# Two half-images side by side on the partitions behind the channel shuffle, in a grouped-convolution and deformable-convolution kernel

### What is the reference?

```python
def _gn(v, G=32, eps=1e-05):            # mean and variance over 16 channels and all pixels
    ...
# first block: 3x3 convolution in 8 groups of 64 channels, then the shuffle
out = lax.conv_general_dilated(x, kernel, (1, 1), [(1, 1), (1, 1)], feature_group_count=8) + bias
out = out.reshape(B, 8, 64, 1024).transpose(0, 1, 3, 2).reshape(B, 512, 32, 32)
...
# second block
out = relu(bn1(conv1x1(x, conv1_w, conv1_b)))       # 512 -> 128 channels
offset = conv3x3(out, off_w, off_b)                 # 128 -> 18
out = deform_conv3x3(out, offset, dconv_w, dconv_b) # bilinear samples at 9 moved taps, 128 -> 128
out = relu(bn3(conv1x1(bn2(out), conv2_w, conv2_b)))# 128 -> 512
...
x = x + L0_conv(_gn(x))
x = x + L1_conv(_gn(x))
```

### What was edited?

x is loaded twice: once as before, by 128 channels (xc, one buffer), and once (xl, three buffers) with pixel half 0 of a 64-channel group on partitions 0 to 63 and pixel half 1 on partitions 64 to 127. The grouped convolution computes the high and the low weights' products one after the other into the same 64 partitions of the bank, for the even group in partitions 0 to 63 and the odd group in 64 to 127, so the sum over the parts is made in the bank: 36 matmuls with 64 output columns in place of 18 with 128, for each pair of groups and pixel half. ScalarE copies one bank for two groups, in permuted order, and the shuffle becomes 4 transposes of 128 x 128 where there were 16 matmuls with 64 columns. The first 1x1 convolution takes two matmuls of 64 input rows for one of 128, the output convolution two of 64 output columns for one of 128; output convolutions of both halves run together, after the whole image is sampled, in slots 9 to 16. The residual sums are made in place in xl and stored from there, and the buffer is loaded again after the store has landed. The statistics of the second normalisation are kept for each of 8 groups on both halves, and combined by another averaging matrix (halves). The tie of the third gather is in both kernels.

```diff
...
-    XBUFS = 4
+    XBUFS = 3
+    CYCLE = 6
...
-        xs = sb("xs", [128, XBUFS, QUADS, PIX], f32)
+        xc = sb("xc", [128, QUADS, PIX], f32)
+        xl = sb("xl", [128, XBUFS, GROUPS, HALF], f32)
         split1 = sb("split1", [128, GROUPS, PLANE], f16)
         wg = sb("wg", [128, GROUPS, TAPS, 2 * GIN], f16)
-        conv_sb = sb("conv_sb", [128, 3, PIX], f32)
+        conv_sb = sb("conv_sb", [128, 2, PIX], f32)
...
-        mid = sb("mid", [128, HALF], f32)
-        res = sb("res", [128, QUADS, HALF], f32)
+        mid = sb("mid", [128, 2, HALF], f32)
+        res = sb("res", [128, 2, HALF], f32)
...
-        CONV_FIRST = {3: (3, 1), 4: (4, 0), 5: (4, 1), 6: (5, 0), 7: (5, 1), 8: (6, 1), 9: (7, 0),
-                      12: (0, 1), 13: (1, 1)}
-        CONV_THEN = {2: (3, 0), 7: (6, 0), 9: (7, 1), 11: (0, 0), 12: (1, 0), 16: (2, 0), 17: (2, 1)}
+                step(t, t % CYCLE, t >= 1, t >= 0, t >= -1, True)
+            with eng.Fori(0, (IMAGES - 4) // CYCLE) as j:
+                for k in range(2, 2 + CYCLE):
+                    step(CYCLE * j + k, k % CYCLE, True, True, True, True)
+            step(IMAGES - 2, (IMAGES - 2) % CYCLE, True, True, True, False)
+            step(IMAGES - 1, (IMAGES - 1) % CYCLE, True, True, False, False)
+            step(IMAGES, IMAGES % CYCLE, True, False, False, False)
+
+
+
+        CONV_FIRST = {3: 7, 4: 8, 5: 9, 6: 10, 7: 11, 8: 13, 9: 14, 12: 1, 13: 3}
+        CONV_THEN = {2: 6, 7: 12, 9: 15, 11: 0, 12: 2, 16: 4, 17: 5}
...
+        OUT_CONV = {9: 0, 10: 1, 11: 2, 12: 3, 13: 4, 14: 5, 15: 6, 16: 7}
+        STORE = {11: 0, 13: 1, 15: 2, 17: 3}
+        RELOAD = {12: 0, 14: 1, 16: 2}
+        RELOAD_LAST = 4
...
+                def load_shuffled(image, buf, q):
+                    for half in (0, 1):
+                        src = x[bass.ds(image, 1), q, :, half * HALF:(half + 1) * HALF]
+                        sp.dma_start(xl[64 * half:64 * half + 64, buf, 2 * q:2 * q + 2, :],
+                                     src.rearrange("a (e c) n -> (a c) e n", e=2)).then_inc(xl_loaded[q], 16)
...
+                        sp.wait_ge(norm1_done, count(3 * QUADS, new, 3 * (q + 1 - QUADS)))
+                        sp.dma_start(xc[:, q, :], x[bass.ds(new, 1), q].rearrange("a p n -> (a p) n"))\
+                          .then_inc(xc_loaded[q], 16)
+                if a1 and not a2:
+                    load_weights()
+                    load_constants()
...
+                    if tail and s in STORE:
+                        q = STORE[s]
+
+                        sp.wait_ge(sum_done, count(GROUPS, t - 1, 2 * q + 2))
+                        if q == 0:
+                            sp.sem_inc(sp_passed, 1)
+                        for half in (0, 1):
+                            dst = out[bass.ds(t - 1, 1), q, :, half * HALF:(half + 1) * HALF]
+                            sp.dma_start(dst.rearrange("a (e c) n -> (a c) e n", e=2),
+                                         xl[64 * half:64 * half + 64, (u - 1) % XBUFS, 2 * q:2 * q + 2, :])\
+                              .then_inc(stored[q], 16)
+                    if a1 and a2 and s in RELOAD:
+                        q = RELOAD[s]
+
+                        if tail:
+                            sp.wait_ge(stored[q], count(32, t - 1, 32))
+                        else:
+                            sp.wait_ge(mid_done, count(2 * QUADS, nxt, 2 * q + 2))
+                        load_shuffled(new, (u + 2) % XBUFS, q)
+                    if a2 and s == RELOAD_LAST:
+                        q = QUADS - 1
+
+                        if isinstance(t, int) and t < 2:
+                            sp.wait_ge(mid_done, count(2 * QUADS, t, 2 * QUADS))
+                        else:
+                            sp.wait_ge(stored[q], count(32, t - 2, 32))
+                        load_shuffled(nxt, (u + 1) % XBUFS, q)
...
-            def relu_out(image, half, q):
-                act.wait_ge(out_done, count(2 * QUADS, image, half * QUADS + q + 1))
-                act.wait_ge(stored[q], count(32, image, 16 * half))
-                nc.scalar.activation(res[:, q, :], out_ps[:, :], ACT.Relu, bias=bn_t[:, 2 + q:3 + q],
-                                     scale=bn_s[:, 2 + q:3 + q]).then_inc(relu_done, 1)
-
-            def conv_to_sbuf(image, g, half):
-                act.wait_ge(conv_done, count(2 * GROUPS, image, 2 * g + half + 1))
-
-                act.wait_ge(shuf_done, count(2 * QUADS, image, 2 * ((g - 3) // 2) + 2 if g >= 3 else 0))
-                nc.scalar.activation(conv_sb[:, g % 3, half * HALF:(half + 1) * HALF], pair_ps[half][:, :],
-                                     ACT.Identity, bias=bias0[:, g:g + 1]).then_inc(conv_out, 1)
+            def relu_out(image, g):
+                act.wait_ge(out_done, count(GROUPS, image, g + 1))
+                act.wait_ge(sum_done, count(GROUPS, image, g - 1))
+                nc.scalar.activation(res[:, g % 2, :], out_ps[:, :], ACT.Relu, bias=bn_t[:, 2 + g:3 + g],
+                                     scale=bn_s[:, 2 + g:3 + g]).then_inc(relu_done, 1)
+
+            def conv_to_sbuf(image, n):
+                q, half, part = n // 4, n // 2 % 2, n % 2
+                if part == 0:
+                    return
+                act.wait_ge(conv_done, count(2 * QUADS, image, 2 * q + half + 1))
+
+                act.wait_ge(shuf_done, count(2 * QUADS, image, 2 * q - 2))
+                by_place = conv_sb[:, q % 2, :].rearrange("p (j h c) -> p c h j", h=2, j=COLS // 2)
+                nc.scalar.activation(by_place[:, half * (GIN // 2):(half + 1) * (GIN // 2)],
+                                     pair_ps[half][:, :].rearrange("p (c h j) -> p c h j", h=2, j=COLS // 2),
+                                     ACT.Identity, bias=bias0[:, q:q + 1]).then_inc(conv_out, 1)
...
-                    w = slice(q * CH, (q + 1) * CH)
-                    nc.scalar.activation(w1_norm[:, w], w1[:, w], ACT.Identity, scale=gs2[:, 3, q:q + 1])\
-                      .then_inc(w1_done, 1)
+                    for g in (2 * q, 2 * q + 1):
+                        w = slice(g * CH, (g + 1) * CH)
+                        op = nc.scalar.activation(w1_norm[:, w], w1[:, w], ACT.Identity, scale=gs2[:, 3, g:g + 1])
+                    op.then_inc(w1_done, 1)
...
-                def add_residual(image, buf, half, q):
-                    dve.wait_ge(relu_done, count(2 * QUADS, image, half * QUADS + q + 1))
-                    nc.vector.tensor_tensor(res[:, q, :], res[:, q, :],
-                                            xs[:, buf, q, half * HALF:(half + 1) * HALF], ALU.add)\
+                def add_residual(image, buf, g):
+                    dve.wait_ge(relu_done, count(GROUPS, image, g + 1))
+                    nc.vector.tensor_tensor(xl[:, buf, g, :], res[:, g % 2, :], xl[:, buf, g, :], ALU.add)\
                       .then_inc(sum_done, 1)
...
-                def add_shuffled(image, buf, q, half):
-                    dve.wait_ge(shuf_done, count(2 * QUADS, image, 2 * q + half + 1))
-                    h = slice(half * HALF, (half + 1) * HALF)
-                    nc.vector.tensor_tensor(xs[:, buf, q, h], shuf_ps[half][:, :], xs[:, buf, q, h], ALU.add)\
+                def add_shuffled(image, buf, q, part):
+                    if part == 0:
+                        dve.wait_ge(xl_loaded[q], count(32, image, 32))
+                    dve.wait_ge(shuf_done, count(2 * QUADS, image, 2 * q + part + 1))
+                    dst = xl[:, buf, 2 * q:2 * q + 2, part * (HALF // 2):(part + 1) * (HALF // 2)]
+                    nc.vector.tensor_tensor(dst, shuf_ps[part].rearrange("p (e n) -> p e n", e=2), dst, ALU.add)\
                       .then_inc(mid_done, 1)
...
-            def out_conv(image, half, q):
-                if q == 0:
-                    pe.wait_ge(d_out, count(2, image, half + 1))
-                pe.wait_ge(relu_done, count(2 * QUADS, image, half * QUADS + q))
-                nc.tensor.matmul(out_ps[:, :], w2[:, q * 128:(q + 1) * 128], mid[:, :], start=True, stop=True)\
-                  .then_inc(out_done, 1)
-
-            def group_conv(image, g, half):
-                pe.wait_ge(w_low, g // 2 + 1)
-                pe.wait_ge(low1_done, count(2 * QUADS, image, g + 1))
-                pe.wait_ge(conv_out, count(2 * GROUPS, image, 2 * g + half - 1))
-                if g == 2:
-                    pe.wait_ge(h_done, count(2, image - 1, half + 1))
+            def out_conv(image, g):
+                if g == 0:
+                    pe.wait_ge(d_out, count(2, image, 2))
+                pe.wait_ge(relu_done, count(GROUPS, image, g))
+                for half in (0, 1):
+                    op = nc.tensor.matmul(out_ps[64 * half:64 * half + 64, :], w2[:, g * GIN:(g + 1) * GIN],
+                                          mid[:, half, :], start=True, stop=True)
+                op.then_inc(out_done, 1)
+
+            def group_conv(image, n):
```

(103 more changed lines are left out.)

134 lines of the change are left out of this document (62 added, 72 removed).

### What does the profiler show before the change?

One profiled execution on the slowest core, in us unless ns is written; L12 is line 12 of the kernel. 1 busy time (PEld: TensorE's weight loads), 2 busy tenths in 40 slices (PEclk: granted clock), 3 DMA queues, 4 the chain that ended last, 5 costly groups with the idle time before them and its releaser, 6 DMA issues.

```text
span 2093.9 us, 32210 instructions
## 1 busy us (share of the span) xinstructions
PE 1759.4 (84%) x10144; PEld 975.4 (47%) x10144; DVE 1398.5 (67%) x3450; ACT 963.4 (46%) x1475; POOL 1201.4 (57%) x1160
## 2 busy tenths in 40 slices
PE   4988898988898898889889888889888889987545
PEld 2545454544545454455545444444454545444322
DVE  5447587575677758577776856758576776757654
ACT  6545454353553545454454545435454544523212
POOL 0036566555665656566566656557555556657673
PEclk9989899998999989999999999889999999999766
DMA  6055657566675756667576666657666566565764
GB/s 194 1 176 161 206 176 245 171 202 208 210 235 162 251 185 215 221 209 231 163 243 197 211 213 202 213 159 227 200 213 223 172 228 195 178 214 182 241 208 147
DMA packets 142937, 412.98 MB, mean 197 GB/s; under 512 B 24614, under 2 KB 25126, under 8 KB 142758
## 3 DMA queue, kind: packets, MB, share of 16 engines
q0 software_dynamic: 92160, 302.06, 48.1%
q1 hardware_dynamic: 50598, 108.71, 14.0%
HBM read 339.37 MB, written 71.30 MB: 196 GB/s over the span
## 4 chain that ended last, share of the span: by engine, by line
PE 41%; DVE 21%; another core or an unknown queue 15%; issue 12%; ACT 6%; POOL 2%; DMA 1%; SPq 1%; ACTq 0%; DVEq 0%; POOLq 0%
PE bank L778 12%; DVE sb_rows L570 8%; PE bank L760 7%; PE bank L792 6%; DVE sb_val L578 5%; PE bank L767 3%; DVE sb_split L611 3%; PE bank L751 3%; PE bank L868 3%; PE bank L846 3%; PE bank L811 2%; POOL sb_rows L335 2%; DVE sb_raw L626 2%; ACT sb_split L409 1%
## 5 line engine op out<-in xcount | busy, mean ns | idle before, releaser
L335 POOL DMA_INDIRECT sb_rows<-table,sb_ridx x1152 | 1197.0, 1039 | 851.9 <-issue 425.6
L778 PE MATMUL bank<-sb_split,sb_wg 128*128 128x512 f16 x2304 | 583.5, 400 | 43.5 <-ACT sb_conv_sb L381 31.5
L570 DVE SCALAR_TENSOR_TENSOR sb_rows<-sb_rows,sb_frac 128x256 f32<-128x256 f32 x1152 | 491.3, 479 | 107.6 <-DMA sb_rows<-table,sb_ridx 82.9
L778 PEld LDWEIGHTS bank<-sb_split,sb_wg 128*128 128x128 f16 x2304 | 225.5, 101 | 356.3 <-issue 127.5
L619 DVE TENSOR_TENSOR sb_xs<-bank,sb_xs 128x512 f32<-128x512 f32 x128 | 88.3, 690 | 416.6 <-remote 309.1
L578 DVE SCALAR_TENSOR_TENSOR sb_val<-sb_rows,sb_frac 128x128 f32<-128x128 f32 x1152 | 328.7, 347 | 54.3 <-PE bank L751 30.7
L792 PE MATMUL bank<-sb_fold_sb,sb_conv_sb 128*64 128x64 f32 x4096 | 291.8, 286 | 83.5 <-issue 69.6
L760 PE MATMUL bank<-sb_valT,sb_wd 128*128 128x512 f32 x576 | 349.0, 690 | 10.7 <-issue 9.6
L363 ACT ACTIVATE sb_valT<-bank 128x512 f32<-128x512 f32 x288 | 171.4, 595 | 362.1 <-remote 199.6
L381 ACT ACTIVATE sb_conv_sb<-bank,sb_bias 128x512 f32<-128x512 f32 x256 | 173.7, 686 | 321.1 <-PE bank L778 188.5
L792 PEld LDWEIGHTS bank<-sb_fold_sb,sb_conv_sb 128*64 128x64 f32 x4096 | 262.6, 206 | 124.2 <-issue 107.3
(11 more groups left out here) (77 smaller groups left out, 1092.4 us busy)
## 6 DMA issues: line engine op xcount, KB each, us to landing
table<-sb_table_sb SPq DMA_DIRECT2D x144, 256.0 KB
sb_xs<-x SPq DMA_DIRECT2D x64, 512.0 KB
out<-sb_res SPq DMA_DIRECT2D x128, 256.0 KB
sb_rows<-table,sb_ridx POOLq DMA_INDIRECT x1152
sb_rows<-w_group SPq DMA_DIRECT2D x8, 288.0 KB, 9.4
sb_wd<-w_def SPq DMA_DIRECT2D x1, 576.0 KB
sb_w<-w_in SPq DMA_DIRECT2D x1, 256.0 KB
sb_w<-w_out SPq DMA_DIRECT2D x1, 256.0 KB
```

The source lines that it names most:

```text
L335: pool.indirect_dma_start(out=rows[:, (c % RING) * PER + i, :], out_offset=None, in_=tables[u % 2], in_offset=bass.IndirectOffsetOnAxis(ap ...
L570: op = nc.vector.scalar_tensor_tensor(r[:, 0:2 * CH], r[:, 2 * CH:4 * CH], frac[:, parity, half * PER + i, k, 0:1], r[:, 0:2 * CH], ALU.mu ...
L778: op = nc.tensor.matmul(pair_ps[half][:, :], wg[:, g, k, :], plane(split1[:, g, :], ky + half * HROWS, kx, HROWS), start=k == 0, stop=k == ...
```

### How fast was the old version?

| | |
|---|---|
| median of 3 runs | 2096.07 us (2092.15 to 2115.77) |
| the profiled execution | 2095.71 us, span 2093.9 us |
| TensorE (PE), matmuls | 1759.4 us busy, 84% |
| TensorE weight loads (PEld) | 975.4 us, 47% |
| VectorE (DVE) | 1398.5 us, 67% |
| ScalarE (ACT) | 963.4 us, 46% |
| GpSimd (POOL) | 1201.4 us, 57% |
| DMA | 412.98 MB, mean 197 GB/s |
| chain that ended last | PE 41%, DVE 21%, unknown 15%, issue 12%, ACT 6% |

### What happened to the run time?

Run time went down by 3.0%.

The changed kernel took 2039.3 us (2027.5 to 2049.5), the kernel before 2094.1 us: a ratio of 0.970, 95% interval 0.965 to 0.975. It is faster, by 55 us and not by 139; the time lies just inside the range given, with the sign as forecast and the size less than half of it.

The account below looks back on a forecast made before the run. TensorE was taken to bound the kernel; 13.4 - 1 = 12.4 us an image, a fourth lost to waits, gave 9.3 x 16 = 149 us, less 10 for the end: 139 us, about 1955 us, range 1880 to 2045.

Parts of the forecast that it names:

- the sign as forecast: Whole kernel: the change makes it faster; chance 0.80 of faster by over 1%, 0.07 within 1%, 0.13 slower.
- what the shuffle saves on TensorE: Shuffle: a part falls from 2.02 to 0.60 us; eight parts an image give 11.4 us.
- The idle time: TensorE ahead of the shuffle: 83.5 us idle, 5.2 us an image, of which 2 us were counted as saved.
- that TensorE bounds the kernel, so that three quarters of its saving become time: Whole image: TensorE busy 110 of 114.9 us; a fourth of 12.4 us lost to waits, leaving 9.3 us an image.
- that the grouped convolution moves at no price: Grouped convolution: twice the matmuls with half the columns; neighbours overlap, so 9 pairs again take about 2.15 us.
- the longer end: End of the run: all output convolutions behind the second half make the last image drain about 10 us later.
- the later load of x: First load of x, issued behind the last store, with x loaded a second time: 1 us an image taken off.
- ScalarE's eight copies: ScalarE's list: loses eight copies of 0.69 us, off the path.
- The way to the other side: 1x1 convolutions: float32 half-array pairs do not overlap, time near 2150 us; chance of slower by over 1% 0.13.

### Why the prediction had the right sign and two and a half times the size

**The main cause.** The kernel gained because the shuffle's 16 matmuls of 64 columns became 4 whole 128 x 128 transposes: with that part alone, the kernel before took 1979.2 us beside 2078.3 us, a ratio of 0.951. That kernel can't be used, since it no longer adds the high and low parts and reads only half the columns of the convolution's copy; the rest of the change is what makes the cheap shuffle correct, and it cost 0.970 - 0.951 = 1.9%, about 40 us. Of the forecast's miss of 84 us one half is this cost; the other is that even the shuffle alone missed the ratio of 1955/2096 = 0.933 that the forecast stood for, by 1.8%. Whether the transposes are cheap because they are fewer, because they fill the array or because they read the copy without stride, no run tells apart.

**Right: what the shuffle saves on TensorE.** The prediction took 2.02 - 0.60 us for each of eight parts, 11.4 us an image, and 2 us of idle time beside them. With the shuffle alone TensorE's busy time fell by 13.4 us an image (107.7 to 94.3), so this term was rather too small than too large. The idle time was not saved: TensorE stood idle for 15.3 us an image before and for 21.2 with the shuffle alone.

**Wrong: that TensorE bounds the kernel, so that three quarters of its saving become time.** It was read from 84% busy and from 114.9 us an image. That length was itself misread: it came from a line that also runs in the short first steps (its first two intervals are 45.5 and 69.2 us); by the gathers an image took 123.0 us, so TensorE stood idle for 15 us of it and not for 5. With the shuffle alone 13.4 us of TensorE became 7.5 us of time, 56%; with the grouped convolution of the changed kernel put back to full-width matmuls, 4.9 us became 1.4. And with one gather of four taken from each chunk (an image has 18 chunks of 512 samples, one for each slot) the kernel before took 1837 us, a ratio of 0.8765, with all its TensorE work, and the changed kernel 1803 us, 0.8665. So a quarter of the gathers was worth more than the cheap shuffle. The "Perfetto Trace Analysis" page of the Trainium skill, under "Identifying the Most-Contended Engine", tells to optimise the engine of highest occupancy first, and warns that matmul busy time does not tell how close TensorE is to its roofline. Here it did not tell either what a saving was worth: 18 gathers less an image, on an engine that was 57% busy, brought 16.7 us, and 13.4 us less of the one that was 84% busy brought 7.5.

**How the two limits mix.** A gather costs GpSimd 0.95 us and 0.30 us to the next, so a chunk of four can't take less than 5.0 us. Worked out from the starts of the gathers, the mean distance in us from one chunk to the next, for images 1 to 13 (shuffle: the kernel before with the cheap shuffle alone):

```
chunk        0    1    2    3    4    5    6    7    8    9   10   11   12   13   14   15   16   17
before     5.0  7.1  6.3  5.9  7.5  6.1  7.2  7.6  7.3  5.3  5.1 10.2  7.0  6.6  5.8  5.7  7.5 10.2
shuffle    5.1  5.2  6.9  6.0  5.9  6.4  5.8  7.1  6.3  5.4  5.6  6.9  8.9  6.1  5.3  6.8  7.8  8.4
after      5.2  6.6  6.0  7.1  5.1  6.5  6.6  7.3  7.3  5.3  6.8  7.0  7.8  6.8  6.2  6.4  7.5  7.4
```

Chunks 0 and 9 stand at the gathers' pace in all three and can give nothing back; with three gathers they took 3.8 to 4.0 us. The chunks of 10.2 us gave most, and some grew (chunk 12). But most chunks lie well above 5.0 us, so this floor is only a part of the answer. The other part that the trace shows is the tie: the third gather of a chunk waits until TensorE has transposed the values of an earlier one. From 300 to 1500 us GpSimd waited for this 196.6 us in the kernel before, 115.3 in the changed kernel and 88.2 with the shuffle alone. TensorE's list holds back the gathers, and the gathers hold back the values that TensorE is to transpose, so each limits the other. That the slack of three chunks is too small to even this out is a reading of the table; no run changed the depth of the ring or the tie.

**Not settled.** If the gathers' floor alone had eaten the saving, the change should be worth more with three gathers a chunk. It was worth less: an image went from 106.3 to 104.0 us, 2.3 us of time for 4.5 us of TensorE, and the time by about 1.1% in place of 3.0%. So why about half of TensorE's saving does not become time stays open. Taking a gather away also did more than shorten GpSimd's list. In the kernel before, TensorE's idle time by "issue" fell from 144 to 45 us in sum over its groups, and its granted clock rose from 0.93 to 0.99 in the stretch from 300 to 1500 us, with 100.3 us busy an image in place of 107.7; and only one gather of a chunk was left behind the tie, where there had been two. How much of the 259 us is GpSimd's pace and how much these, no run tells apart. It is not bandwidth: with 302 MB of gathers cut to 161 MB the changed kernel took 2030.7 us, a ratio of 0.970, and a gather still took 946 ns. The Trainium skill's "DMA: Bandwidth & Descriptors", under "SWDGE vs HWDGE vs iDMA", says that descriptors of DMAs issued from GpSimd are computed by a program on its cores; that a gather takes as long for half the bytes agrees with it. No run changed the number of rows of a gather.

**Wrong: that the grouped convolution moves at no price.** Pairs of half-width matmuls overlap, as forecast: 18 took 2.17 us. But a run of them costs 2.11 us from start to start against 1.98, and with twice the instructions TensorE stood idle by "issue" for 85.8 us ahead of them, 31.3 with full-width matmuls. Putting those back alone took the changed kernel from a ratio of 0.970 to 0.960, about 20 us; the intervals (0.965 to 0.975 and 0.9545 to 0.9655) just touch. The change as a whole lowered TensorE's busy time by 5.8 us an image, and not by the 13.4 of the shuffle alone; 4.9 of the 7.6 us between came back with the full-width matmuls. It is the one part of the 40 us that a run isolates.

**Right: the longer end.** About 10 us were forecast because all eight output convolutions stand behind the second half; from the last gather to the end it took 33.5 us in place of 23.6 (25.2 with the shuffle alone, so some 8 of the 40 us lie here).

**Of no cost that shows: the later load of x.** The prediction took 1 us an image off for it. ScalarE waited 76.0 us for it over the run. With the load of 13 of the 16 images issued as soon as its buffer came free, the wait fell to 14.0 us and the time stayed at 2041.2 us, a ratio of 0.968. With the second load cut to 16 of 512 columns it was 2036.7 us, 0.967. The 16 us that were booked are too few to be told from nothing in these intervals.

**Too large, and off the path: ScalarE's eight copies.** They were booked as 8 x 0.69 us less an image. The eight that remain, in permuted order, take 1149 ns each where one took 686, so their sum fell from 173.7 to 147.0 us over the run, 1.7 us an image.

**The way to the other side did not come.** The forecast's rival was that half-array float32 pairs run one after another. The first 1x1 convolution's 512 records took 126.3 us where 256 took 117.8, the output convolution's 512 took 148.4 us where 256 took 152.5: pairs overlap in rows and in columns of the array, in float32 too.

### What carries over to other kernels?

Before time is booked for work taken off the busiest engine, ask what each stretch costs without that work, and which other engine waits for it and is waited for in turn: here four gathers took 5.0 us of every chunk and the third of them waited for TensorE, and a saving of 13.4 us became 7.5. Take the length of a step from its steady part. Cutting one suspect (a gather of four) in both kernels told more than any share of busy time: it showed that the gathers count, and also that they aren't the whole reason why the saving was lost. And when a change joins several parts, time the part that carries the gain alone, even if its result can't be used: here it beat the whole by 1.9%, which is the price of the layout that makes it correct.

### What did the runs show of the hardware?

- A gather of 128 rows takes GpSimd 946 to 949 ns at the median, for rows of 2 KB and of 1 KB alike.
- TensorE's idle time by "issue" fell with fewer gathers, and not with fewer bytes: summed over its groups 144 us in the kernel before and 45 us with a quarter fewer gathers; 177 us in the changed kernel, 76 with fewer gathers, and 183 us with gathers of half the bytes. It goes by TensorE's own instructions too: 106 us in the kernel before with the cheap shuffle alone, 104 us in the changed kernel with the full-width convolution, both with all gathers. By what way the gathers act on it, no run shows.
- Less work on TensorE did not raise its granted clock, from 300 to 1500 us: 0.93 before, 0.93 in the changed kernel, 0.90 with the shuffle alone, and 0.99 with fewer gathers and the work of before. One stretch of the changed kernel shows a fall: ScalarE waits 6.70 us for x, TensorE stands idle for 4.45 us, and from 1047 to 1051 us the granted clock is 0.50, the lower level of 1.2 GHz, where it was 1.00 from 1038 to 1043 us. ScalarE's timeline, TensorE's, and the two stretches:

```profile
1045.58 1.06 ACT L429 ACTIVATE sb_norm<-sb_xc 128x1024 f32<-128x1024 f32 x1 [6.70 <-DMA sb_xc<-x]
```

```profile
1047.35 1.09 PE L788 MATMUL bank<-sb_eye_sb,sb_val 128*128 128x128 f32 x4 [4.45 <-issue]
```

```profile
1038.00:1043.00 5.00, 4.29 (x26) 2.06 (x26) 4.68 (x6) 0.88 (x2) 4.70 (x2) 1.00 0.50 138
1047.00:1051.00 4.00, 3.65 (x15) 1.77 (x15) 1.50 (x5) 3.19 (x7) 3.09 (x4) 0.50 1.01 351
```

- ScalarE's copy of a bank into places 512 bytes apart takes 1149 ns, the contiguous one 686 ns, for the same 128 x 512 elements. The row of the contiguous one, from the kernel before:

```profile
L381 ACT ACTIVATE sb_conv_sb<-bank,sb_bias 128x512 f32<-128x512 f32 x256 | 173.7, 686 | 321.1 <-PE bank L778 188.5
```
